# A graph layer with an in-kernel sort: new order of transfers, tiles and fills, a full sort, and spans of 40 nodes

**Profiler page.** One profiled execution on the slowest core, in us unless ns is written; L12 is line 12 of the kernel. 1 busy time (PEld: TensorE's weight loads), 2 busy tenths in 40 slices (PEclk: granted clock), 3 DMA queues, 4 the chain that ended last, 5 costly groups with the idle time before them and its releaser, 6 DMA issues. The chain is left out here.

```text
span 2785.0 us, 54596 instructions
## 1 busy us (share of the span) xinstructions
PE 2524.0 (91%) x15779; PEld 2002.7 (72%) x15779; DVE 2111.2 (76%) x6600; ACT 1462.1 (53%) x3191; POOL 1586.9 (57%) x1629
## 2 busy tenths in 40 slices
PE   1466499999999999999999999999999999869998
PEld 1455278778778788777777777877877878746665
DVE  6677478777777778787778787877777777777775
ACT  5566255555555555555555555555555555433332
POOL 0011477777777777777777777777777777300000
PEclk9867699999999999999999999999999999979998
DMA  7577333343433333333334343334343433222221
GB/s 225 161 271 243 116 102 107 101 109 99 111 100 108 101 108 105 103 104 104 105 103 108 100 110 98 108 100 111 97 111 98 111 100 108 68 63 84 84 83 57
DMA packets 123197, 312.34 MB, mean 112 GB/s; under 512 B 29499, under 2 KB 43260, under 8 KB 123016
## 3 DMA queue, kind: packets, MB, share of 16 engines
q0 software_dynamic: 91808, 231.27, 30.5%
q1 hardware_dynamic: 30472, 79.53, 8.6%
q10 hardware_dynamic: 864, 0.92, 0.1%
HBM read 260.25 MB, written 38.45 MB: 107 GB/s over the span
## 5 line engine op out<-in xcount | busy, mean ns | idle before, releaser
L873 PEld LDWEIGHTS ps_sum<-hot,msg 128*128 128x128 f32 x7840 | 1061.1, 192 | 375.3 <-issue 346.4
L873 PE MATMUL ps_sum<-hot,msg 128*128 128x44 f32 (+1 forms) x7840 | 1123.1, 283 | 0.9 <-DVE msg L983 0.9
L734 POOL DMA_INDIRECT epay<-pay,ids x784 | 786.8, 1004 | 303.3 <-issue 187.4
L744 POOL DMA_INDIRECT got<-table,epay x784 | 770.3, 983 | 238.9 <-issue 236.1
L859 PE MATMUL ps_w<-wf,hT 128*128 128x512 f32 x1568 | 832.3, 613 | 0.0
L966 DVE SCALAR_TENSOR_TENSOR dot<-got,epay,dot 128x128 f32<-128x128 f32 x1568 | 449.6, 347 | 427.5 <-ACT dot L791 420.6
L798 ACT COPY ps_w<-bias 128x512 f32<-128x512 f32 x784 | 463.0, 591 | 287.5 <-DVE msg L983 274.3
L791 ACT ACTIVATE dot<-got,epay 128x128 f32<-128x128 f32 x784 | 250.4, 390 | 472.9 <-DMA got<-table,epay 429.1
L983 DVE TENSOR_TENSOR msg<-ps_w,got 128x384 f32<-128x384 f32 x784 | 425.3, 542 | 0.0
L981 DVE TENSOR_TENSOR msg<-ps_w,got 128x256 f32<-128x256 f32 x784 | 323.1, 412 | 6.7 <-PE ps_w L859 5.9
L859 PEld LDWEIGHTS ps_w<-wf,hT 128*128 128x128 f32 x1568 | 250.0, 194 | 7.8 <-issue 1.3
(11 more groups left out here) (176 smaller groups left out, 2545.5 us busy)
## 6 DMA issues: line engine op xcount, KB each, us to landing
node_sums<-zeros SPq DMA_DIRECT2D x8, 1573.5 KB, 25.6
node_sums<-in_edges SPq DMA_DIRECT2D x16, 784.0 KB, 9.4
pay<-node_sums SPq DMA_DIRECT2D x16, 784.0 KB, 8.3
epay<-pay,ids POOLq DMA_INDIRECT x784, 2.3
got<-table,epay POOLq DMA_INDIRECT x784, 3.6
x_t<-in_x SPq DMA_DIRECT2D x50, 250.0 KB
table<-table_rows POOLq DMA_DIRECT2D x50, 250.0 KB, 6.6
x<-in_x SPq DMA_DIRECT2D x25, 500.0 KB
```

Source lines behind the costliest of these rows:

```text
L734: pool.indirect_dma_start(pay[gr.slot][:, t, :], None, a["pay"], bass.IndirectOffsetOnAxis(ap=ids4[gr.slot][:, t:t + 1], axis=0)).then_inc ...
L744: pool.indirect_dma_start(got[gr.slot][:, t, :, :].rearrange("p b c -> p (b c)"), None, a["table"], bass.IndirectOffsetOnAxis(ap=pay[gr.sl ...
L873: last = nc.tensor.matmul(acc[:, cols, :].rearrange("p b w -> p (b w)"), m[:, b, :], hots.rearrange("p b w -> p (b w)"), start=(t == 0 and ...
```

**Starting point.**

| | before |
|---|---|
| time, median of 3 runs | 2795.49 us (2794.48 to 2802.22) |
| the profiled execution: its own time, its span | 2786.84 us, 2785.0 us |
| TensorE matmul (PE) busy | 2524.0 us (91%) |
| TensorE weight load (PEld) busy | 2002.7 us (72%) |
| VectorE (DVE) busy | 2111.2 us (76%) |
| ScalarE (ACT) busy | 1462.1 us (53%) |
| GpSimd (POOL) busy | 1586.9 us (57%) |
| stretch 0 to 325 us: PE, DVE, ACT busy | 149.80, 215.87, 181.53 us |
| stretch 400 to 2400 us: PE, DVE, ACT busy | 1969.52, 1572.39, 1113.28 us |
| stretch 2500 to 2785 us: PE, DVE, ACT busy | 274.54, 199.48, 93.48 us |

**Computes.**

```
xn  = layernorm(x)
xs, xv = xn[:, :128] @ W_in2f_s, einsum(xn[:, 128:], W_in2f_v)     # the table, 6250 x 512
u   = edge_weight_vec / norm                                       # unit vectors of the edges
h   = softplus(edge_attr_20 @ Wf1 + bf1) - log 2
W   = (h @ Wf2 + bf2) * rcut
msg = products of xs[dst], xv[dst], u and W                        # per edge
agg = segment_sum(msg, src, 6250)
S, V = agg @ W1_s, agg @ W1_v ;  S = softplus(S) - log 2 ;  x = x + [S @ W2_s, V @ W2_v]
x   = x + ffn(layernorm(x))     # nibbles of x decoded, three layers for add and sub, one-hots added
```

**Modification.** The keys are sorted in full in every stage but the last. The window holds 40 nodes. In `prepare`, the payload is loaded, stored, and the sums cleared by one transfer each on GpSimd's queue in place of 16, 16 and 8 pieces on SyncE's; the table's stores move to SyncE's queue behind the loads; five x tiles are loaded ahead of the edge vectors; ScalarE squares the vectors at its turn 3 and takes the root at turn 13, not before turn 0 and at turn 20; the last table tile is projected before the keys' last turns. In `sum_edges` the first gather goes ahead of the third fetch. In `finish`, absolute values come before the fills, two x chunks are loaded ahead of the weights and two behind, the small weights go to GpSimd's queue, chunk 0 is added up before the first layer's weights are split, and the fifth softplus block is taken inside the loop.

```diff
-PIECES, CLEARS = 16, 8
-FIRST_PIECE, FIRST_STORE = 6, 26
-WIN = 44
+WIN = 40
-ZERO = 1049
+ZERO = 629
 # prepare
-        LEFT = {10: 1, 11: 2, 12: 2, 13: 3, 14: 3, 15: 4, 16: 5, 17: 9}
-        FINISH_AT = (4, 13, 26, 38, 51, 64, 75, 85, 92, 103)
-        TILES_AT = (16, 16, 20, 22, 25, 27, 30, 33, 36, 39, 41, 45, 47, 49, 49)
+        LEFT = {17: 9}
+        FINISH_AT = (5, 16, 29, 37, 50, 67, 79, 92, 106, 121)
+        TILES_AT = (16, 17, 21, 22, 26, 28, 32, 34, 38, 41, 45, 48, 50, 50, 50)
-                if stage == 6:
+                if stage == 5:
                     squares()
 # SyncE
+            for i in range(5):
+                load(i)
             sp.dma_start(rvec[:, :, :], a["edge_attr_3"]).then_inc(s_edge, 16)
...
-                if i < FIRST_PIECE + PIECES:
-                    load_piece(i - FIRST_PIECE)
-                if i == FIRST_STORE:
-                    sp.wait_ge(s_unit, 3)
-                if FIRST_STORE <= i < FIRST_STORE + PIECES:
-                    store_piece(i - FIRST_STORE)
-            sp.wait_ge(s_pay_out, 16 * PIECES)
-            sp.wait_ge(s_zeros, 1)
-            for n in range(CLEARS):
...
+            behind = RING + 2
+            for i in range(RING, NT + behind):
+                if i < NT:
+                    normed.wait(sp, i - RING)
+                    load(i)
+                if i >= behind:
+                    store(i - behind)
 # GpSimd
+            pool.dma_start(pay[:, :, :], a["edges"]).then_inc(s_pay, 16)
             pool.memset(zeros[:, :], 0.0).then_inc(s_zeros, 1)
-            for i in range(NT):
-                drained.wait(pool, i)
-                pool.dma_start(a["table"][i * P:(i + 1) * P, :], table_rows[i % ROWS][:, :])...
+            pool.wait_ge(s_unit, 3)
+            pool.dma_start(a["pay"].rearrange("(p j) r -> p j r", p=C), pay[:, :, :]).then_inc(s_pay_out, 16)
+            pool.wait_ge(s_pay_out, 16)
+            pool.dma_start(keep["node_sums"]..., zeros...to_broadcast([C, 4 * NP // ZERO, ZERO])).then_inc(s_cleared, 16)
+            pool.wait_ge(s_cleared, 16)
 # ScalarE
-                if n == 20:
+                if n == 3:      # the three squares of rvec, before: ahead of the loop
+                if n == 5:      # w_in scaled, before: ahead of the loop
+                if n == 13:
                     act.wait_ge(s_rsq, 1)
                     nc.scalar.activation(rnorm[:, :], rsq[0], ACT.Sqrt).then_inc(s_rnorm, 1)
 # TensorE
+                if at < made == NT:
+                    project(NT - 1)
                 at = made
                 turn_keys()
             pe.wait_ge(s_ends, 1)
             ...
-            for i in range(at, NT):
-                turn(i)
-                project(i - 1)
-            project(NT - 1)
 # sum_edges, GpSimd
                 fetch(g0.later(1))
+                gather(g0)
                 fetch(g0.later(2))
-                gather(g0)
                 gather(g0.later(1))
 # finish, SyncE
-            for s in range(4):
+            for s in range(2):
                 sp.dma_start(x[:, s, :, :], rows_of[s]).then_inc(s_x[s], 16)
...
-                for dst, src in weights:
+                for dst, src in blocks:
                     sp.dma_start(dst, src).then_inc(s_w, 16)
+            for s in range(2, 4):
+                sp.dma_start(x[:, s, :, :], rows_of[s]).then_inc(s_x[s], 16)
 # finish, GpSimd
+                for dst, src in weights:
+                    pool.dma_start(dst, src).then_inc(s_w_few, 16)
 # finish, VectorE
+            sizes(0)
+            sizes(1)
             for t in (l1_raw, l1, l2, l3):
                 nc.vector.memset(t[:, :, :], 0.0)
...
+            add_logs(0)
+            sizes(2)
             add_rows(c0)
+            add_logs(1)
+            sizes(3)
+            split_first()
+            decode(c0)
+            add_logs(2)
             add_rows(c1)
-            decode(c0)
+            add_logs(3)
```

More of the change, by code:

```diff
@@ L470, in _, with load, store @@
             sp.dma_start(src[:, :], a["src"]).then_inc(s_src, 16)
+            def load(i):
+                sp.dma_start(x_t[i % RING][:, :], a["x"][i * P:(i + 1) * P, :]).then_inc(s_x[i % RING], 16)
+            def store(i):
+                drained.wait(sp, i)
+                sp.dma_start(a["table"][i * P:(i + 1) * P, :], table_rows[i % ROWS][:, :]).then_inc(s_tab[i % ROWS], 16)
+            for i in range(5):
+                load(i)
             sp.dma_start(rvec[:, :, :], a["edge_attr_3"]).then_inc(s_edge, 16)
@@ L474, in _ @@
             sp.dma_start(w_in_raw[:, 1, :], a["W_in2f_v"]).then_inc(s_w_in, 16)
[L476 to L488, removed]
+            for i in range(5, RING):
                 load(i)
-                if i >= FIRST_PIECE:
-                    load_piece(i - FIRST_PIECE)
             sp.wait_ge(s_zero, 1)
@@ L495, in _ @@
                 sp.dma_start(keep["wf1"][ROW * t + NRBF:ROW * t + NRBF + 1, t, :], a["bf1"]).then_inc(s_wf1, 16)
-            for i in range(RING, NT):
-                normed.wait(sp, i - RING)
-                load(i)
-                if i < FIRST_PIECE + PIECES:
-                    load_piece(i - FIRST_PIECE)
-                if i == FIRST_STORE:
-                    sp.wait_ge(s_unit, 3)
-                if FIRST_STORE <= i < FIRST_STORE + PIECES:
-                    store_piece(i - FIRST_STORE)
-            sp.wait_ge(s_pay_out, 16 * PIECES)
-            sp.wait_ge(s_zeros, 1)
-            sums = keep["node_sums"][:, :, :].rearrange("p b n -> p (b n)").rearrange("p (a z) -> p a z", z=ZERO)
-            for n in range(CLEARS):
-                some = slice(n * (4 * NP // ZERO // CLEARS), (n + 1) * (4 * NP // ZERO // CLEARS))
-                sp.dma_start(sums[:, some, :], zeros[:, :].unsqueeze(1).to_broadcast([C, 4 * NP // ZERO // CLEARS, ZERO])).then_inc(s_cleared, 16)
+            behind = RING + 2
[5 more added lines that the diff above has]
+                    store(i - behind)
             sp.wait_ge(s_wf1, 16 * 2 * TPG)
-            sp.wait_ge(s_cleared, 16 * CLEARS)
+            for s in range(ROWS):
+                sp.wait_ge(s_tab[s], 16 * (NT // ROWS + (s < NT % ROWS)))
         @block.gpsimd
@@ L522, in _ @@
                                pattern=[[-1, C]], channel_multiplier=1).then_inc(s_id, 1)
+            pool.dma_start(pay[:, :, :], a["edges"]).then_inc(s_pay, 16)
             pool.memset(zeros[:, :], 0.0).then_inc(s_zeros, 1)
-            for i in range(NT):
-                drained.wait(pool, i)
-                pool.dma_start(a["table"][i * P:(i + 1) * P, :], table_rows[i % ROWS][:, :]).then_inc(s_tab[i % ROWS], 16)
-            for s in range(ROWS):
-                pool.wait_ge(s_tab[s], 16 * (NT // ROWS + (s < NT % ROWS)))
+            pool.wait_ge(s_unit, 3)
+            pool.dma_start(a["pay"].rearrange("(p j) r -> p j r", p=C), pay[:, :, :]).then_inc(s_pay_out, 16)
+            pool.wait_ge(s_pay_out, 16)
+            pool.wait_ge(s_zeros, 1)
+            pool.dma_start(keep["node_sums"][:, :, :].rearrange("p b n -> p (b n)").rearrange("p (a z) -> p a z", z=ZERO),
+                           zeros[:, :].unsqueeze(1).to_broadcast([C, 4 * NP // ZERO, ZERO])).then_inc(s_cleared, 16)
+            pool.wait_ge(s_cleared, 16)
         @block.scalar
@@ L597, in _ @@
                         root_of(n // BATCH)
-                if n == 20:
+                if n == 3:
+                    act.wait_ge(s_edge, 32)
+                    for m in range(3):
+                        nc.scalar.activation(rsq[m], rvec[:, m, :], ACT.Square).then_inc(s_sq, 1)
+                if n == 5:
+                    act.wait_ge(s_w_in, 32)
+                    nc.scalar.mul(w_in[:, :, :], w_in_raw[:, :, :], RC).then_inc(s_w_in, 1)
+                if n == 13:
                     act.wait_ge(s_rsq, 1)
@@ L1044 @@
 NF = 9
-N_FIRST, N_WEIGHTS = 20, 24
+N_FIRST, N_BLOCKS, N_FEW = 20, 8, 16
 PARTS = 3
@@ L1140, in finish, with soft_at @@
         OUTS = 6
+        EARLY = 4
+        def soft_at(ch, later=0):
+            n = (ch.it - later + 4) // 5
+            return n if EARLY <= n < N // SOFT and ch.it - later == 5 * n - 4 else None
         def bank(ch, n):
             return ps_l[(ch.slot * OUTS + n) % 4]
+        wa, ws = a["Wa"], a["Ws"]
+        first, blocks, weights = [], [], []
+        for w, col in ((wa, (0, 0, C, 2, 0)), (ws, (1, 1, C, 2, HI))):
+            first_block, _, _, rest_block, at = col
+            for r, rows in ((0, slice(0, 2)),) + tuple((3 + 2 * n, slice(FLAG_IN, FLAG_IN + 2)) for n in range(PARTS)):
+                first.append((l1_raw[r:r + 2, first_block, :], w[0, rows, 0:C]))
+                first.append((l1_raw[r:r + 2, rest_block, at:at + HI], w[0, rows, C:GE_DIM]))
+        for m, bias in ((0, a["ba"]), (1, a["bs"])):
+            first.append((l1_raw[2:3, m, :], bias[0:1, 0:C]))
+            first.append((l1_raw[2:3, 2, m * HI:(m + 1) * HI], bias[0:1, C:GE_DIM]))
+            weights.append((b2[:, m:m + 1], bias[1:2, 0:C].rearrange("a c -> c a")))
```

(57 more changed lines are left out.)

60 lines of the change are left out of this document (28 added, 32 removed).

**After the run.** Change in run time: +1.9%.

The kernel became slower: 2852.13 us (median; 2845.06 to 2857.64) against 2795.49, a ratio of 1.0194 with a 95% interval of 1.015 to 1.0238. The profiled execution took 2857.64 us with a span of 2855.7 us. TensorE was busy for 2535.0 us, VectorE for 2120.3, ScalarE for 1461.5.

A forecast was written before the change was run, and what follows sets the result against it. The prediction took VectorE's sort chain to bound the first stage and TensorE the loop. Savings of 11 (first stage), 4 (first gather), 14 (loop) and 8 (last stage), 37 us off 2795, gave 2758 us, between 2730 and 2788.

The forecast's parts named there:

- The strongest way to the other side: First stage: waits stay, or single transfers on one queue end after the sort; about 2810 us; chance of slower 0.07.
- earlier x loads, the root at turn 13 and new places for the batches: First stage: these remove some 30 us of VectorE's waits for standard deviations (37 us) and one square root (16 us).
- Twenty more sort passes: First stage, VectorE: twenty added compare passes at 1.32 us each cost 26 us, straight on the stage's chain.
- The hole of 10 us behind the sort: First stage's end: projecting the last table tile before the ends are spread, not after, gives 7 us.
- First gather ahead of the third group's fetches: Loop: the first gather goes ahead of the four fetches of the third group, saving 4 us.
- 14 us in the loop from the window of 40: Loop on TensorE: the 264-column product shrinks to 240, 9 us; the 132 and a shorter copy give 5 us.
- 8 us in the last stage: Last stage: first-layer weights follow two x loads, not four, and chunk 0 is done meanwhile, saving about 8 us.

**Why the prediction was wrong.**

The prediction was 2758 us, 37 us less than before; the kernel took 2852.13, 57 us more. The strongest way to the other side that it named, 2810 us, fell short as well.

**The step that failed** is "earlier x loads, the root at turn 13 and new places for the batches should remove some 30 us" of VectorE's idle time in the first stage; together with 7 us from a hole behind the sort, and against 26 us of added sort passes, this was to make the stage 11 us shorter. The new places were taken as the cause of when tiles come, and the transfers as free. They were not: the stage ended 72.3 us later (382.98 against 310.67), and VectorE's idle time in it grew from 97.2 to 144.2 us. 58.8 of the 72.3 are the lateness of the last x tile's sum (306.80 against 248.01 us), the other 13.5 the longer way from there to the end, where added passes run (76.2 us; with the old sort put back it was 54.7). The sort waits at fixed places for tiles and for what is made of them, so their lateness became its own: 45.82 us idle for the first batch of deviations, 24.80 and 38.21 us for two turns of the keys. The other places did not bear out the term either: with the first stage's transfers put back, the order of the first x loads among them, and all else as changed, the idle time fell by 22.0 us, 8.0 of them in the hole. That leaves 14 of the 30, and the stage was 3.2 us longer than before, not 11 shorter.

**The main cause is the first stage's rearranged transfers, 74 us**: with these alone as before, and the sort, window, loop and last stage of the change, the kernel took 2778.4 us in place of 2852.1. Two things in them act together.

- The table's stores now share SyncE's queue with the x loads, and 125-row transfers there keep only about 5 of 16 DMA engines busy: with nothing else moving the share is 0.33, at 125 GB/s, and the trace's packet records show five or six packets under way, never fewer than five. One tile in and one tile of the table out are 500 KB (of 1,024 bytes), 100 KB for each of five engines, and they take 4.05 us: 25.3 GB/s per engine. From that rate two estimates follow. A payload piece of 784 KB spread over sixteen adds 49 KB to each: 149 KB, 6.03 us; 6.0 us was measured when pieces ran in one queue with such loads and stores. With the stores on GpSimd's queue, if spread over all sixteen, it is 50 + 49 + 16 = 115 KB, 4.65 us; 4.67 was measured in the kernel before (tiles 28 to 41). The Trainium skill ("DMA: Bandwidth & Descriptors", section "Why a DMA increments its semaphore by 16 and not by 1") says that a plain copy uses the largest number of engines up to 16 that divides its slowest dimension, with an exception for some copies from GpSimd, which use up to all sixteen. By that rule 125 rows give 5; the traces agree, with the share of 0.33, the five packets under way and the 6.0 us. Moved alone into the kernel before, the stores made tile 43 of 50 late by 32 us, and that kernel, with the clears moved to GpSimd's queue in exchange, took 2854.6 us, 60 more. With loads and stores cut into 112 and 13 rows, the changed kernel took 2814.1 us, 38 less, and the stage ended at 343.70.
- The payload's load and store and the clear, 12.5 MB each, now run as single transfers, each all at once and not paced by the tiles. The second tile came 18.8 us after the first while the load ran, another was waited for 28 us during the store, and they came 14 to 16 us apart during the clear; from tile 28 to tile 34 (of 50, counted from 0) it took 90.7 us in place of 28.3. Of the 69 us by which the stage shortens when all transfers go back, 39 go with the cut rows; about 30 remain, and they lie between tiles 28 and 43, where these transfers run. That remainder is a subtraction: no run had both the cut rows and paced pieces.

How much each has of the 69 us depends on the order in which they are taken away, but two ways come out alike, at about 40 for the stores' queue and the five engines and 30 for the single transfers. With the payload and the clear back in pieces on SyncE's queue and the table's stores left there, the last tile (49) came 40.9 us later than with all transfers as before (278.51 against 237.62); with the single transfers on GpSimd's queue it came another 28.3 later (306.80). With the rows cut and the single transfers left, it came 31.7 later (269.36). Neither is a clean split: the first kernel clears behind the last tile and so pays for that after it (94.9 us to the stage's end in place of 76.2), and the second also cuts the x loads, which had the same shape in the kernel before. Cutting the stores alone gave 15 us of time, and the further 23 came when the x loads were cut too. Pacing the bulk alone, on GpSimd's queue, gave 5 us: it gained 33 us by tile 43, and lost 28 again because the clear's pieces then ran beside the last tiles.

**The other terms, one by one.**

- Twenty more sort passes, 26 us: right. With the old sort the stage was 23.3 us shorter, and VectorE was busy for 25.1 us more than before where only the transfers were put back.
- The hole of 10 us behind the sort would give 7: right, 10.16 became 2.17.
- First gather ahead of the third group's fetches, 4 us: nothing was gained, and some lost. Counted from the first stage's end, the first messages come after 23.4 us in place of 28.5, but the second group's one-hots stand at 36.9 against 36.8, the third's at 50.2 against 47.0 and the eleventh's at 134.5 against 131.9.
- 14 us in the loop from the window of 40: about 6. As forecast, the narrow products keep their pace (six in 0.67 us at 44 columns and at 40). From the eleventh to the 191st group, one group took 10.67 to 10.68 us in the three kernels with 44 nodes and 10.64 to 10.65 in the eight with 40: some 0.03 us, 6 us in 196 groups. Against the kernel before the stage is shorter by only 1.8 us, since the slower start takes back 2.6. (With the old sort and 44 nodes put back into the changed kernel it was 2129.2 us, 8 more than before; 4.5 of them stand at the eleventh group.)
- 8 us in the last stage: the wait for the first layer's weights did shrink (3.76 us to 0.89), and the first product of its second layer starts 31.7 us after the loop, not 43.2. In seven of the other eight kernels with this last stage it took 347 to 349 us, some 5 less than the 353.2 of before (in one other kernel with the old last stage it was 360.3). In the profiled execution of the change it took 353.4; its granted clock over the last 71 us was 0.80, against 0.88 before.
- The strongest way to the other side named the single transfers, but as ending after the sort. They ended by about 240 us, 140 us before the barrier. What they delay is the tiles beside them, not the barrier.

**What to carry to other kernels.**

Before a transfer moves to another queue, look at the share of DMA engines it keeps busy and the GB/s while it runs alone: 125-row tiles on SyncE's queue stood at 0.33 and 125 GB/s here, and 112 + 13 rows took 38 us off the kernel. Bulk that has time should be cut into pieces and issued between the small transfers that others wait for, or better behind them: in the kernel before, the clear's eight pieces cost 27 us when they were made to run beside the last tiles and not behind them. Where an engine waits at fixed places for work fed by transfers, price the transfers first: their lateness is what the stage pays, whatever idle time the old trace showed.

**What the runs showed of the hardware.**

- On an engine that two queues share, they are served about packet for packet, whatever the packets' size. Per engine (sixteen for GpSimd's queue, five for SyncE's) there were 15.3 packets of 48 KB beside 15.0 of 2 KB from 10 to 40 us, 15.5 beside 15.0 from 150 to 180, and 97 of 5 KB beside 98 from 200 to 230. The Trainium skill ("DMA: Bandwidth & Descriptors", section "Queues, rings and completion order") says that each engine goes round the queues by whole packets; the counts agree. With the payload moved in packets of 5.3 KB on GpSimd's queue the first tiles came at 10.92 and 20.68 us in place of 25.03 and 43.85.
- The engine that issues can stand still too: issuing the first five x loads held SyncE for 37.57 us, while the payload's load ran, and the loads behind them waited with it.
- DMA engines that look free by the mean are not: 0.33 busy and a third of the 381 GB/s that the payload's load reached (20 to 40 us) was the most that 125-row loads and stores got on that queue. The same bytes cut into 112 and 13 rows moved at 155 GB/s, with sixteen or more packets under way for 15% of the time in place of five or six, and then ScalarE was busy for 19.8 of 20 us and set the pace.
